# Convolution tile 0 in whole fp32 taps instead of a high and a low part

## The edit

From the second chunk on, tile 0 is copied whole into `xin_whole` and convolved with nine fp32 taps from `diag_whole`. The subtraction that made its low part remains for the first chunk alone. GpSimd builds one more block of diagonals (tile 0) after it built that of tile 1. The bank of tile 0's input is released by ScalarE's copy, and the first spread of C waits for that copy too.

```diff
-        xlow_set = count("xlow_set", [("0", "X", 1), ("1", "F", 1)])
+        xlow_set = count("xlow_set", [("0", "F", 1), ("1", "F", 1)])
...
         def in_parts(n, m):
-            return m == 0 or n.off == -2
+            return n.off == -2
...
                     if in_parts(n if m == 0 else n.shift(-1), m):
                         pe.wait_ge(xlow_set.sem, xlow_set.after(n if m == 0 else n.shift(-1), f"{m}"))
-                    elif n.off == 0:
+                    elif n.off == (0 if m else -1):
                         pe.wait_ge(whole_set, 3 - m)
...
                 else:
-                    pe.wait_ge(xlow_set.sem, xlow_set.after(n.shift(-1), "0"))
+                    pe.wait_ge(xin_set.sem, xin_set.after(n.shift(-1), "0"))
...
-            WHOLE1, WHOLE2 = (0, 4, 8, 9), (0, 3, 7, 9)
+            WHOLE1, WHOLE2, WHOLE0 = (0, 4, 8, 9), (0, 3, 7, 9), (0, 5, 7, 9)
...
                     if X and s >= 13:
-                        conv(n, 0, CONV0[s - 13], CONV0[s - 12])
+                        part = CONV0 if in_parts(n, 0) else WHOLE0
+                        conv(n, 0, part[s - 13], part[s - 12])
...
             def whole_taps(m):
-                if m == 1:
-                    pool.wait_ge(filled.sem, filled.after(At(-1), "conv1"))
+                if m < 2:
+                    pool.wait_ge(filled.sem, filled.after(At(m - 2), f"conv{m}"))
...
             whole_taps(1)
+            whole_taps(0)
...
-                    if X and n.off >= 0 and s == 9:
-                        x_low(n, 0)
...
                     if n.off == -1 and s == 8:
-                        x_low(n, 0)
                         for m in range(ND):
```

## What the kernel has to compute

```python
# layer 0, per image: 192 channels, 48 x 48; 384 inner channels, 16 states
xz = einsum('bhwc,oc->bhwo', x_hwc, in_proj_w); xin, z = split(xz, 2)
conv = depthwise_conv3x3(xin, conv_w, padding='SAME') + conv_b
xact = silu(conv)                        # u
xp = einsum('bld,od->blo', x_flat, x_proj_w)   # dt_low, Bp, Cp
delta = softplus(dt_low @ dt_proj_w.T + dt_proj_b)
h_t = exp(delta_t * A) * h_(t-1) + delta_t * u_t * Bp_t   # 2304 steps
y_t = sum_s h_t * Cp_t + u_t * D_param
out = layernorm(y) * silu(z) @ out_proj_w.T @ fuse_w.T + fuse_b
x = x + instance_norm(out)
# layer 1: windows of 4 x 4, sedenion product, gelu, projection, then an MLP 192-768-192
```

## Baseline

| | before |
|---|---|
| median of 3 runs | 705.94 us (704.65 to 706.0) |
| profiled execution, slowest core's span | 703.6 us (cores 701.3 to 703.6) |
| TensorE matmul busy | 620.2 us, 88% |
| VectorE busy | 528.9 us, 75% |
| ScalarE busy | 393.2 us, 56% |
| GpSimd busy | 414.9 us, 59% |

### One profiled run, no edit

How to read it: one execution, slowest core, us unless ns; L and a number is a source line. 1 busy time by engine, 2 the same in 40 slices (tenths; PEclk the granted TensorE clock), 3 DMA queues, 4 the chain that set the end, 5 groups by cost and what they waited for, 6 DMA issues and landing times. The chain is left out here.

```text
span 703.6 us, 10379 instructions; the slowest of 8 cores (701.3 to 703.6 us)
## 1 busy us (share of the span) xinstructions
PE 620.2 (88%) x3651; PEld 502.2 (71%) x3651; DVE 528.9 (75%) x841; ACT 393.2 (56%) x761; POOL 414.9 (59%) x285
## 2 busy tenths in 40 slices
PE   9997699779977988897775779779999999999998
PEld 6664476448655756674554656579999999999997
DVE  6698999899999999999999997495534334343444
ACT  2767666776787678667856764654234124133143
POOL 3199899779988989898899983397000000000000
PEclk9999889899999999999876578999999999999999
DMA  8257666544433334353445510400000000000000
GB/s 182 58 119 116 108 96 111 92 87 93 113 89 94 91 103 103 69 111 94 161 145 140 133 41 1 95 7 2 1 14 1 14 14 1 14 14 2 14 9 18
DMA packets 38691, 48.64 MB, mean 69 GB/s; under 512 B 7152, under 2 KB 37872, under 8 KB 38384
## 3 DMA queue, kind: packets, MB, share of 16 engines
q1 hardware_dynamic: 35520, 44.36, 28.7%
q10 hardware_dynamic: 3120, 3.62, 1.5%
HBM read 45.90 MB, written 2.06 MB: 68 GB/s over the span
## 5 line engine op out<-in xcount | busy, mean ns | idle before, releaser
L909 POOL TENSOR_TENSOR drive<-du,brow 128x1152 f32<-128x1152 f32 x95 | 252.1, 2654 | 10.3 <-DMA brow<-rows_dram 10.3
L1010 DVE TENSOR_TENSOR_SCAN hst<-far,carry,drive 128x384 f32<-128x384 f32 x160 | 155.0, 1002 | 2.4 <-ACT far L714 2.3
L714 ACT ACTIVATE far<-delta,aneg 128x384 f32<-128x384 f32 x192 | 111.2, 584 | 66.9 <-DVE hst L1010 64.8
L500 PE MATMUL gather<-ident,prod 128*128 128x128 f32 x864 | 127.0, 299 | 8.5 <-ACT gather L714 8.2
L500 PEld LDWEIGHTS gather<-ident,prod 128*128 128x128 f32 x864 | 114.0, 156 | 20.7 <-issue 13.8
L1317 POOL TENSOR_SCALAR trs<-tmv 96x3 f32<-96x3 f32 x16 | 6.8, 423 | 194.1 <-DVE tmv L1682 193.5
L884 POOL TENSOR_TENSOR prod<-hst,crow 128x384 f32<-128x384 f32 x96 | 98.5, 1026 | 32.7 <-DVE hst L1010 16.8
L495 PE MATMUL cps<-low,pick_r 128*128 128x384 f32 x96 | 54.2, 564 | 58.0 <-DVE prod L1000 57.6
L1000 DVE TENSOR_TENSOR prod<-hst,cps 128x768 f32<-128x768 f32 x96 | 89.1, 928 | 4.0 <-issue 2.4
L495 PEld LDWEIGHTS cps<-low,pick_r 128*128 128x128 f32 x96 | 20.0, 208 | 90.9 <-DVE prod L1000 85.6
L1010 DVE TENSOR_TENSOR_SCAN hst<-gather,carry,drive 128x384 f32<-128x384 f32 x80 | 79.7, 996 | 3.0 <-PE gather L500 1.6
(11 more groups left out here) (242 smaller groups left out, 1292.1 us busy)
## 6 DMA issues: line engine op xcount, KB each, us to landing
brow<-rows_dram SPq DMA_DIRECT2D x96, 192.0 KB, 3.4
crow<-crows_dram SPq DMA_DIRECT2D x96, 192.0 KB, 3.6
out_dram<-x_a SPq DMA_DIRECT2D x8, 144.0 KB, 1.8
weights<-wmm_dram ACTq DMA_DIRECT2D x1, 1024.0 KB, 7.3
weights<-wkt_dram ACTq DMA_DIRECT2D x1, 1024.0 KB, 6.8
x_a<-x_dram SPq DMA_DIRECT2D x1, 936.0 KB, 8.5
out_dram<-x_b SPq DMA_DIRECT2D x8, 72.0 KB, 2.0
weights<-wmt_dram ACTq DMA_DIRECT2D x1, 512.0 KB, 6.0
```

Source lines behind the costliest of these rows:

```text
L500: return nc.tensor.matmul(gather_flat[:, bass.ts(b, P)], src[:, b % ND, bass.ts(b // ND, P)], ident[:], is_transpose=True, start=(s == 0 a ...
L714: nc.scalar.activation(decay[m], delta[:, par, m, :], ACT.Exp, scale=aneg[:, m, s:s + 1]).then_inc(decayed.sem, 1)
L909: nc.gpsimd.tensor_tensor(drive[:, t % RING], du[:], brow[:, t % RING, :].unsqueeze(1).broadcast_to([P, ND, TC]), ALU.mult).then_inc(drive ...
L1010: nc.vector.tensor_tensor_scan(hst[:, s % RING, m, :], decay[m], drive[:, s % RING, m, :], carry[:, s, m:m + 1] if n.off else 0.0, ALU.mul ...
```

## Timing with the edit

The edit hardly moved the run time (+0.33%).

The changed kernel takes 708.03 us (707.74 to 708.5, 5 runs) against 705.94 us before (704.65 to 706.21, 5 runs): ratio 1.0033, 95% interval 1.0021 to 1.0046. The forecast of 703.6 us, with a range of 702.2 to 705.1 us, missed on the other side.

A forecast was written before the change was run, and what follows sets the result against it. The prediction took VectorE's back-to-back scans to set the pace through the middle of the first stage. It summed 705.9 - 2.2 - 0.3 = 703.4 us, said 703.6 us with a little lost at the joints, range 702.2 to 705.1 us.

The forecast's parts named there:

- What tile 0 costs on TensorE: TensorE, tile 0's convolution per chunk: 18 half-matmuls of 497 ns, 8.9 us, in place of 27 of 343 ns, 9.3 us.
- TensorE isn't the limit there: Middle of the first stage: VectorE sets the pace, so TensorE's 0.3 us saving per chunk counts nothing.
- The gain of 0.54 us per subtraction: VectorE, four chunks: removing tile 0's subtraction moves the following scan up by 0.54 us, 2.2 us in all.
- The shift survives the meeting points: Step-size addition waits 0.36 us for ScalarE, whose chain shifts too; GpSimd, 1.66 us ahead, keeps over a microsecond.
- The 0.3 us for VectorE's wait for the copy: One chunk: of VectorE's 1.4 us wait for ScalarE's copy of tile 0, 0.3 us counted as gain.
- The total of that gain, 2.5 us: Whole kernel: 2.2 us from four subtractions and 0.3 us from the copy wait, both taken off 705.9 us.
- Layer 1 takes the gain over unchanged: Layer 1 starts when layer 0 ends, so it keeps layer 0's whole gain.
- The prologue at zero: Prologue: softplus releases the next step, and GpSimd's additional diagonal falls into its 10 us wait; zero for both.
- The way to the other side that was named, a lower clock through whole taps: TensorE's clock drops where scans wait; half a microsecond lost in five chunks, about 707 us; slower by over 0.2%: 0.08.

## Afterwards

### Why the prediction was wrong

**The main cause.** The whole fp32 taps of tile 0 keep TensorE busy 1.1 us longer each time, in a stretch where TensorE sets the pace, and the subtraction taken off VectorE gives back about 0.55 us. Around the change from one chunk to the next TensorE has an unbroken run, three of them in the kernel, and each lengthened from 32.87 to 34.00 us at full clock: 3.4 us in all. With the whole taps alone, subtraction kept, the kernel took 709.42 us against 705.87 us (+3.55 us); with the subtraction left out alone it took 704.41 us (-1.46 us). The sum is +2.09 us, and the change measured +2.09 us (705.94 to 708.03 us); as each half is known to about 1 us, the match to the hundredth is chance.

The profiled execution of each kernel, medians over the eight cores in us. A chunk is scanned in 16 states, 0 to 15; the spread of a state is the matmul that copies its row of C to all partitions, which VectorE's product of that state reads. "Unbroken run" is one of TensorE's three; a pass is one of the two matmul instructions of a whole fp32 tap. The last column is the median time of the runs.

| kernel | unbroken run | first four chunks | fifth chunk | time |
|---|---|---|---|---|
| before | 32.87 | 263.4 | 65.9 | 705.9 |
| subtraction left out alone | 32.86 | 261.9 | 67.1 | 704.4 |
| whole taps alone | 34.00 | 266.7 | 67.0 | 709.4 |
| both (the change) | 34.00 | 265.6 | 67.3 | 708.0 |
| both, eight taps in place of nine | 33.32 | 263.6 | 67.6 | 706.5 |
| both, four passes moved behind the spread of state 15 | 33.98 | 264.2 | 68.9 | 708.3 |

- **What tile 0 costs on TensorE: the step that failed.** The forecast multiplied the length of one instruction by their number, 18 x 497 ns against 27 x 343 ns, and found the whole taps 0.3 us cheaper. Those lengths overlap. Ten whole-tap passes last 3.51 us together, so one starts every 0.334 us; the fp32r products start every 0.18 us. The right sum is 6.0 us against 4.9 us, and its sign is the other one. It could be read from the trace of before, where tiles 1 and 2 already used whole taps, eight passes in 2.84 us: (2.84 - 0.50) / 7 = 0.334 us. The Trainium skill ("TensorE: Matmul & The Clock Gate", "Single matmul latency" and "Back-to-back issue gap") keeps the two apart for bf16 at full clock: (398 + N) / 2.4 ns for one matmul and, for isolated ones, N / 2.4 + 2.5 ns from one to the next. By that page an estimate for 398 columns is 332 and 168 ns; the fp32r products here show 343 and 182 ns, so the trace agrees within a tenth. For a stream in which each matmul has its weight load the same section gives less, about 131 ns at N = 512; the 182 ns at 398 columns here, each with a weight load, don't agree with that. "Perfetto Trace Analysis" of the Trainium skill ("Engine Utilization") halves TensorE's output rate for FP32_LOW_HIGH. If that is the form of these passes, an estimate for 398 columns is twice 166 ns, 332 ns, and the trace agrees, with 334 ns.
- **"TensorE isn't the limit there": wrong in three stretches of half a chunk each.** It was judged by VectorE's small idle gaps. TensorE had no gap for 32.87 us, from the spread of state 13 to the wait at state 6 of the next step, while VectorE waited 0.54 us for it at state 15 and started a state every 3.8 us, not every 3.6 us as elsewhere, with gaps too short for the timeline to list. So a difference on TensorE, which the forecast set to nothing, goes into that stretch one for one: with one tap (two passes, 0.67 us) left out the run shrank from 34.00 to 33.32 us.
- **The gain of 0.54 us per subtraction: right in size, but not in all four chunks.** The scan behind it comes 0.57 us sooner in the changed kernel (1.84 us in place of 2.41 us after the scan pair or scan ahead of it began), and with the subtraction alone left out the fourth chunk took 65.72 us in place of 66.24 us on core 1. The first four chunks together gained 1.5 us and not 2.2 us.
- **"The shift survives the meeting points": wrong in the first chunk for VectorE's step-size addition, and wrong for TensorE.** In the first chunk, with the subtraction alone left out, state 9 started 0.54 us sooner, the step-size addition then took 4.61 us in place of 4.08 us, and state 12 started 48.1 us after state 0, as in the kernel before. GpSimd works without a gap up to there on both of these cores (5 of the kernel before, 7 without the subtraction); what holds the addition wasn't isolated. At the end of the fourth chunk the whole taps ate the shift at state 15, where VectorE arrived 0.49 us early and left 0.39 us late.
- **The 0.3 us for VectorE's wait for the copy: not shown.** In the kernel before the second chunk took 67.4 us on the two cores with that wait and 65.9 to 66.1 us on the other six. Without the subtraction it took 66.3 to 67.7 us, so no gain from it shows in the chunk's length.
- **The total of that gain, 2.5 us, was too large.** Alone it was worth 1.5 us. In the fifth chunk TensorE's granted clock was 0.87 in place of 0.95 (core 5, 300 to 366 us; medians over the cores 0.87 and 0.91), more of it at 1.2 GHz, and the chunk grew from 65.9 to 67.1 us. That the moved timing causes the other placing of these stretches wasn't isolated.
- **"Layer 1 takes the gain over unchanged": not quite.** The changed kernel lost 2.2 us by the first scan of the fifth chunk and another 1.4 us in that chunk, where the subtraction and tile 0's taps are no longer at work except at its start; layer 1 then took 277.0 us in place of 277.9 us (medians over the cores). So part of how the total came out at +2.09 us is the placing of the stretches at 1.2 GHz.
- **The prologue at zero: right.** The first scan starts at 34.4 us against 34.6 us (medians over the cores), so neither GpSimd's additional block of diagonals nor the later first wait cost anything there.
- **The way to the other side that was named, a lower clock through whole taps: not the cause.** Its time of about 707 us was near by chance. In 286 to 306 us, where the 1.42 us wait for the spread stands in place of 0.54 us, the granted clock was 1.00 in both kernels (2.4 GHz), and over the whole span it was 0.94 to 0.95 in both. The lower clock in the fifth chunk came without any whole taps of tile 0 too, when the subtraction alone was left out.
- **The place of the passes doesn't matter within the stretch.** With four passes moved from ahead of the spread of state 15 to behind it the kernel took 708.32 us; the wait of 1.42 us there vanished and one of 1.28 us for a gather (the matmuls that collect the products) stood five microseconds later. With one tap (two passes) left out the stretch at state 15 got 0.65 us shorter, but the kernel, at 706.49 us, gained 1.5 us and not 3.5 us against the changed one.

### What to carry to other kernels

Price a stream of matmuls by the distance from start to start (for a row "xK": total length less one instruction's length, over K - 1), never by the mean length, and do it for both forms before one replaces the other: here 9 fp32 taps in 18 passes cost 6.0 us and 27 fp32r products 4.9 us. To learn who sets the pace in a stretch, list the idle gaps of every engine in it; an engine that has none can be the limit, even if another is busy for longer over the whole (in 60 to 345 us VectorE was busy for 96% and TensorE for 84%). Where more than one has none, as TensorE and GpSimd here, a run that takes a little work off one of them tells. When work is moved from one engine to another, look for the stretches where each of them can be the limit and price both: the gain in the one and the loss in the other add up.

### What the runs showed of the hardware

Two forms with near lengths (497 and 343 ns, a ratio of 1.45) had start distances of 334 and 182 ns, a ratio of 1.84. And a change of some tenths of a microsecond in layer 0 went with another placing of the stretches at 1.2 GHz: the fifth chunk took 65.9 us in the kernel before, 67.1 us without the subtraction and 67.6 us with eight taps (medians over the cores), though TensorE's instructions in that chunk are the same in all three but for the last few convolution matmuls of tile 0 at its start. In the kernel before itself five cores took 65.8 to 65.9 us for it (granted clock 0.90 to 0.95) and three 67.1 to 67.2 us (0.87 to 0.90). That is as large as the effects under study, so single stretches with little or no time at half clock told more than totals.
